# Keys of a criss-cross attention stored in blocks of four lines by two columns

**Profiler page.** How to read it: one execution, slowest core, us unless ns; L and a number is a source line. 1 busy time by engine, 2 the same in 40 slices (tenths; PEclk the granted TensorE clock), 3 DMA queues, 4 the chain that set the end, 5 groups by cost and what they waited for, 6 DMA issues and landing times.

```text
span 5817.1 us, 112173 instructions
## 1 busy us (share of the span) xinstructions
PE 5124.9 (88%) x41538; PEld 4072.8 (70%) x41538; DVE 3031.8 (52%) x3879; ACT 2055.6 (35%) x2847; POOL 1267.8 (22%) x1067
## 2 busy tenths in 40 slices
PE   8997999789988999799978998899978998777777
PEld 6877687777777687778777777768777777733333
DVE  6445654566355744565356644574456545543333
ACT  3242335233433335223523343333523352322222
POOL 1440036002520135003600253013500361000000
PEclk9898989889998989899988999898989998889999
DMA  6379836994589737983699558973799369979999
GB/s 218 120 213 278 260 106 210 263 282 154 181 217 270 230 110 211 280 274 104 210 245 276 178 167 211 283 234 104 217 275 284 102 204 240 284 291 428 428 428 405
DMA packets 854754, 1377.88 MB, mean 237 GB/s; under 512 B 41008, under 2 KB 729680, under 8 KB 822480
## 3 DMA queue, kind: packets, MB, share of 16 engines
q1 hardware_dynamic: 647536, 898.83, 54.2%
q10 hardware_dynamic: 206688, 471.95, 21.6%
HBM read 898.21 MB, written 453.55 MB: 232 GB/s over the span
## 4 chain that ended last, share of the span: by engine, by line
issue 66%; POOL 15%; DMA 11%; PE 6%; DVE 1%; SPq 1%; POOLq 0%; ACT 0%; ACTq 0%; DVEq 0%
DMA att<-y_dram 9%; POOL xs L398 8%; POOL pbuf L412 5%; POOL att L404 3%; PE bank L1014 2%; PE pair L1014 1%; DMA vbuf<-v_dram 1%; PE pair L966 1%; PE pair L891 1%; DMA xs<-v_dram 1%; PE misc L986 0%; SPq L330 0%; ACT vbuf L465 0%; PE bank L976 0%; SPq L311 0%
## 5 line engine op out<-in xcount | busy, mean ns | idle before, releaser
L891 PE MATMUL pair<-wv_hi,xs 128*128 128x512 f32 x4608 | 1648.5, 423 | 19.1 <-POOL xs L398 11.5
L398 POOL TENSOR_TENSOR xs<-xt,xs 128x512 fp32r<-128x512 f32 x576 | 790.8, 1374 | 3530.6 <-ACT xs L458 3529.9
L783 DVE SCALAR_TENSOR_TENSOR qk<-pair,cst,qk 128x768 f32<-128x768 f32 x768 | 781.3, 1017 | 761.7 <-PE pair L966 760.0
L891 PEld LDWEIGHTS pair<-wv_hi,xs 128*128 128x128 f32 x4608 | 922.5, 200 | 247.1 <-issue 27.3
L891 PE MATMUL pair<-wv_lo,xs 128*128 128x512 f32 x2304 | 949.0, 412 | 0.0
L653 DVE SCALAR_TENSOR_TENSOR vbuf<-pair,cst,vbuf 128x512 f16<-128x512 f32 x576 | 405.6, 746 | 788.8 <-ACT vbuf L465 788.8
L458 ACT CAST xs<-xt 128x512 fp32r<-128x512 f32 x576 | 379.3, 660 | 1207.0 <-PE pair L891 1168.3
L583 ACT ACTIVATE ytr<-bank,cst 128x512 f16<-128x512 f32 x384 | 262.9, 687 | 1039.6 <-PE bank L976 528.6
L922 PE MATMUL bank<-att,wqk 128*128 128x384 f32 x1536 | 516.4, 499 | 43.2 <-issue 43.2
L966 PE MATMUL pair<-att,vbuf 96*128 96x96 f16 x6144 | 359.3, 225 | 207.5 <-DMA vbuf<-v_dram 204.8
L891 PEld LDWEIGHTS pair<-wv_lo,xs 128*128 128x128 f32 x2304 | 463.8, 201 | 84.7
(11 more groups left out here) (138 smaller groups left out, 6705.8 us busy)
## 6 DMA issues: line engine op xcount, KB each, us to landing
att<-x SPq DMA_DIRECT2D x192, 768.0 KB, 5.7
xt<-x SPq DMA_DIRECT2D x288, 512.0 KB, 3.7
v_dram<-vbuf ACTq DMA_DIRECT2D x288, 512.0 KB, 4.9
qk<-x SPq DMA_DIRECT2D x192, 768.0 KB, 10.5
y_dram<-qk ACTq DMA_DIRECT2D x192, 768.0 KB, 8.4
out<-att ACTq DMA_DIRECT2D x128, 1152.0 KB, 19.1
att<-y_dram SPq DMA_DIRECT2D x120, 1152.0 KB, 17.8
xt<-v_dram SPq DMA_DIRECT2D x256, 384.0 KB, 9.2
```

The costliest lines, as they stand in the source:

```text
L398: pool.tensor_tensor(xs[:, q, 1, :, :], xt[:, t % 2, :, q::SUB], xs[:, q, 0, :, :].bitcast(F32), ALU.subtract).then_inc(xs_lo, 1)
L783: nc.vector.scalar_tensor_tensor(dst, part, v_down, dst, ALU.mult, ALU.add).then_inc(pair_free, 1)
L891: last = nc.tensor.matmul(pair[:, t % 2, q, :], lhs, rhs, start=i == 0, stop=i == len(terms) - 1)
```

**Starting point.**

- time, median of 3 runs: 5811.96 us (5806.0 to 5820.06)
- profiled execution: time, span: 5818.8 us, 5817.1 us
- TensorE matmul busy: 5124.9 us, 88% of the span
- VectorE / ScalarE / GpSimd busy: 3031.8 / 2055.6 / 1267.8 us
- mean granted TensorE clock: 0.919
- bias and eviction of one query/key tile on ScalarE (L495), 128x384: 0.582 us, 192 times
- ScalarE idle before them, waiting for TensorE: 464.5 us in 192 waits
- second image, row energies, 727.90 to 777.85 us: TensorE busy 49.68 of 49.95 us, granted clock 1.00
- second image, column energies, 777.85 to 876.60 us: TensorE busy 98.75 of 98.75 us, granted clock 0.79

**Task.**

```python
# x: 8 x 512 x 96 x 96, float32; 64 query and 64 key channels
q = einsum('nchw,oc->nohw', x, wq) + bq
k = einsum('nchw,oc->nohw', x, wk) + bk
v = einsum('nchw,oc->nohw', x, wv) + bv
e_row = einsum('ncyx,ncyi->niyx', q, k)          # within one line y
e_col = einsum('ncyx,ncix->niyx', q, k)          # within one column x
e_col = where(diag, -1e30, e_col)
attn = softmax(concatenate([e_row, e_col], axis=1), axis=1)
out = einsum('niyx,ncyi->ncyx', attn[:, :w], v) + einsum('niyx,ncix->ncyx', attn[:, w:], v)
x = gamma * out + x
# a second layer whitens groups of 16 channels over all images and positions
```

**Change tried.** The key half of each tile is written to SBUF in another order: blocks of 4 lines by 2 columns of the image stand next to each other (8 f16 elements, 16 bytes, once split into f16 parts). The eviction with bias becomes two ScalarE instructions of 64 partitions each, one for the queries in the old order and one for the keys in the new one. The moving operand of the energies is read through the new layout: a line as pairs of neighbours with a step of 8 elements from pair to pair, a column as four elements two apart within a block, then the next block 384 elements on. The stationary operand, the queries, is laid out and read as before.

```diff
+    BY, BX = 4, 2
...
-        def qk_line(part, o, l):
+        def q_line(part, o, l):
             grid = part[0:D, :].rearrange("p (y x) -> p y x", x=W)
             return grid[:, l, :] if o == 0 else grid[:, :, l]
+
+        def k_line(part, o, l):
+            grid = part[0:D, :].rearrange("p (yb xb y x) -> p yb xb y x", xb=W // BX, y=BY, x=BX)
+            return grid[:, l // BY, :, l % BY, :] if o == 0 else grid[:, :, l // BX, :, l % BX]
...
-                            nc.scalar.activation(qk_raw[:, ds(t * TQ, TQ)], bank[:, u, 0:TQ], ACT.Identity,
-                                                 bias=bias_qk).then_inc(qk_free, 1)
+                            nc.scalar.activation(qk_raw[0:D, ds(t * TQ, TQ)], bank[0:D, u, 0:TQ], ACT.Identity,
+                                                 bias=bias_qk[0:D, :])
+                            nc.scalar.activation(qk_raw[D:2 * D, ds(t * TQ, TQ)].rearrange("p (xb y x) -> p xb y x", y=BY, x=BX),
+                                                 bank[D:2 * D, u, 0:TQ].rearrange("p (y xb x) -> p xb y x", y=BY, x=BX),
+                                                 ACT.Identity, bias=bias_qk[D:2 * D, :]).then_inc(qk_free, 1)
...
-                            last = nc.tensor.matmul(e_lines[e % 2][0:H, r, :], qk_line(q, o, l), qk_line(k, o, l), start=i == 0, stop=i == 2)
+                            last = nc.tensor.matmul(e_lines[e % 2][0:H, r, :], q_line(q, o, l), k_line(k, o, l), start=i == 0, stop=i == 2)
```

More of the change, by code:

```diff
@@ L46, in criss_cross_whitening_kernel @@
     assert NG % QP == 0 and NG // 4 == 3 and NG % 6 == 0 and NQ % QS == 0 and NB % 3 == 0 and NG % 3 == 0
+    assert TQ == BY * W and (HW // 6) % TQ == 0 and W % BX == 0
     assert H == W and NT % 6 == 0 and NB % 2 == 0 and NG % 4 == 0 and H % R == 0 and KC % 2 == 0
```

**Outcome.** Run time went up by 1.1%.

| | before | after |
|---|---|---|
| time, median | 5813.88 us (4 runs, 5806.0 to 5820.06) | 5871.68 us (4 runs, 5864.23 to 5894.01) |
| ratio | 1 | 1.0107, 95% interval 1.0076 to 1.0137 |
| span of the profiled execution | 5817.1 us | 5862.4 us |
| mean granted clock | 0.919 | 0.923 |

The kernel became slower by 1.1%. The two profiled executions differ by 45.3 us, less than the medians (58 us): the one of after is the fastest of its four, the one of before lies above its median.

The account below looks back on a forecast made before the run. The prediction took TensorE to bound the kernel through both stretches of energies. It summed 5812 + 78 (rows) + 5 (second eviction) - 10 (columns) = 5885 us and predicted 5880 us, range 5780 to 5915.

Parts of the forecast that it names:

- Rows pay about 1.75 ns for each 16 bytes they touch, 78 us in all: Row energies: 48 blocks touched for 96 elements, a matmul some 84 ns instead of 50, 96 groups 78 us more.
- Two neighbours in each 16 bytes might already stream at full pace, and the time stays: Rival for the row energies: rows stay at 50 ns a matmul and the time is about 5810 us; chance 0.25.
- Columns gain almost nothing, since the load of the strided queries is as slow as the strided keys: Column energies: load alone holds matmuls near 165 to 173 ns; gain at most 19 us, more likely 5 to 10.
- the sum: Forecast time of the whole kernel: 5812 + 78 (rows) + 5 (second eviction) - 10 (columns) = 5885 us.
- The long load records might be latency and not pace, and columns then fall to about 85 ns a matmul: Rival for the column energies: 200 us go and the time ends near 5600 us; no separate chance given.
- The second eviction costs 5 us: ScalarE's added eviction (0.58 us) hides in waits for TensorE except at each image's last tile: 8 x 0.6 = 5 us.

**Why the prediction was right.**

The main cause of the measured outcome: the blocks of four lines by two columns made the row energies slow, because a row of keys, once 96 neighbours, is now 48 pairs, each in another 16 bytes. The group of 24 row matmuls went from 1.21 to 2.19 us, 96 groups from 118.4 to 209.8 us (+91.4), on an engine that is busy without a break there. With the rows alone read densely again (96 keys that are neighbours in the new layout, in place of the line's own), and all else as changed, the kernel took 5771.94 us, where the change had made it 5871.68.

- *Rows pay about 1.75 ns for each 16 bytes they touch, 78 us in all.* Right, and a little small: 91.4 us. The price had been read from the strided columns of before, 168 to 173 ns for 96 elements each in a place of its own, where load and stream were both strided; that the stream alone is so slow was then an assumption, and the 4.03 us of a column group with a dense load and strided keys bears it out. By the group's distances it is 2.19 us / 24 / 48 = 1.9 ns for each 16 bytes in rows of pairs, and 4.03 us / 24 / 96 = 1.75 ns in strided columns. Blocks of two lines by four columns, where a row reads four of each 16 bytes, gave 1.21 us again: by an estimate from these prices, 24 x 1.8 = 43 ns, which the 50 ns that a dense matmul takes anyway would hide.
- *Two neighbours in each 16 bytes might already stream at full pace, and the time stays.* This rival falls: two cost 91 ns a matmul (2.19 us / 24), four cost 50. The Trainium skill, "SBUF — State Buffer", section "Specifications (TRN2)", asks for at least two hits in a 16-byte line for full bandwidth. If two f16 elements are counted as two hits and taken to be enough, that differs from the measurement here for TensorE, and the measurement decides.
- *Columns gain almost nothing, since the load of the strided queries is as slow as the strided keys.* Right: a column group went from 4.15 to 4.05 us, 8.9 us in all where 5 to 10 had been expected and 10 put into the sum. With a dense load in place of the strided one (queries of a line, not of the column), the changed kernel's column group fell to 1.21 us and its time to 5497.48 us; with a dense load and keys still strided, in the kernel before, the group stayed at 4.03 us. So full pace needs a dense load and a moving read that takes enough from each 16 bytes, and the slower of the two sets the pace. The Trainium skill, "TensorE: Matmul & The Clock Gate", section "Part 2: What happens when you issue a matmul", names two independent read ports, one for the moving operand and one for the load. The runs agree: 4.03 and 4.05 us with one operand strided, 4.15 with both.
- *The long load records might be latency and not pace, and columns then fall to about 85 ns a matmul.* Did not happen: the column matmul is at 4.05 us / 24 = 169 ns.
- *The second eviction costs 5 us.* About right: the wait of the first value matmul for ScalarE grew from 0.94 to 1.53 us an image, eight times 0.6 is 4.7 us; the projection stage as a whole grew by 2.7 us.
- *What the sum lacked*: the value projections between the column groups became 21.1 us shorter in the profiled executions, with a granted clock of 0.84 in the column stretch of the second image where it had been 0.79 (over the eight images 0.82 to 0.87, and 0.79 to 0.84 before). The aggregation, which the change does not touch, took 16.3 us less, and this is not explained here. These two are why the spans differ by 45 us and not by 82. The forecast of 5880 us for 5871.68 is thus closer than its terms: the row term was 13 us too small, and a gain in the value projections and the unexplained one, 37 us together, were left out and lean the other way. The sign and the cause were forecast; that the sum came within 10 us is in part luck.

**What to carry to other kernels.**

Before one operand of a matmul is laid out anew, the load of the other has to be looked at: a short matmul goes at the pace of the slower of its two reads, and a load whose shortest record rises with the stride (116 to 234 ns here) is a limit of its own. A layout that is shared between two directions of reading is a trade, and its block is chosen by the direction that can gain or lose: here four f16 neighbours in each 16 bytes were enough for full pace and two were not, so with the queries left strided the rows should have had the four (5792.62 us against 5871.68).

**What the runs showed of the hardware that had not been expected.**

- Of the unit sizes 8, 16 and 32 bytes only 16 fits the reads of this case. A row of pairs and a column of the blocks of four by two touch equally many units of 8 bytes (48) and, if the blocks start at multiples of 32 bytes, of 32 bytes (24), but 48 and 24 units of 16; they took 91 and 50 ns a matmul, each with a dense load. Whether the price is one for each new 16 bytes or one for each jump was not separated: in every read here that is not dense the two counts are the same.
- A matmul's record grows with a slow load. In the changed kernel the column matmul shows 321 ns; with the load dense, and the same moving read, it shows 203 ns:

```profile
L916 PEld LDWEIGHTS bank<-qk x144: 116/120/120, 754.9 to 797.6; 64*96 64x96 f16 x144
L916 PE MATMUL bank<-qk x144: 202/203/241, 754.9 to 797.6; 64*96 64x96 f16 x144
```

  So the matmul's record alone does not tell which of the two reads is slow. The load's record is the cleaner witness: its minimum is 234 ns when the load is strided, and 116 ns, with a median of 137 or 138, when only the stream is slow.
- Columns with a strided load or a strided stream also cost clock. Between column groups a unit of value projections took 374.5 / 88 = 4.26 us before, 353.4 / 88 = 4.02 us after, and 260.6 / 88 = 2.96 us in the changed kernel with a dense load, with granted clocks of 0.79, 0.84 and 1.00 in the column stretch of the second image. Rows of pairs, at 2.19 us a group, kept 1.00 in all eight images. Of the 367 us by which the dense load shortened the column stretches of the changed kernel, 93 are such value projections and 274 are the groups themselves. In the five kernels whose columns stayed slow, these projections took the longer, the longer the group: about 340 us at 4.03 us a group, 346 and 353 at 4.05, 359 at 4.08, 374 at 4.15 (one profile each). What decides how much clock is lost was not isolated.
- The loss of clock is paid in the value projections and hardly in the strided groups. Two column groups of the second image, kernel before, each with the unit of value projections behind it (PEclk is the granted clock):

```profile
core 0: us, PE busy (x) PEld busy (x) DVE busy (x) ACT busy (x) POOL busy (x), PEclk, DMA share, GB/s
787.76:791.91 4.15, 4.15 (x26) 4.00 (x25) 0.00 (x0) 1.53 (x2) 3.11 (x2) 0.90 0.00 0
791.91:797.32 5.41, 5.41 (x13) 3.79 (x12) 2.68 (x3) 0.00 (x0) 0.00 (x0) 0.50 0.01 3
805.92:810.08 4.16, 4.16 (x26) 4.01 (x25) 0.00 (x0) 1.51 (x2) 3.11 (x2) 1.00 0.00 0
810.08:813.04 2.96, 2.96 (x14) 2.17 (x13) 2.68 (x3) 0.00 (x0) 0.00 (x0) 1.00 0.00 0
```

  The unit took 5.41 us at 0.50, that is 1.2 GHz, and 2.96 us at 1.00, that is 2.4 GHz. All 96 column groups of that kernel lie within 4.14 and 4.17 us, though 47 of them had up to 0.37 of their time at the lower level. None ran wholly at it, so what a strided group would take there is not shown.
